# Key half of sine and cosine first, a reordered beginning, and sixteen row buffers

## The edit

Sine and cosine are made in halves, key first, with the squared mean between the second sine and the second cosine. On VectorE the variance and then the bound product stand right behind the scan, and the turned product of a unit moves behind the bound product of the next one. The order of loads, weight turns and folds at the beginning changes, with the restart pattern set in step 1. The expert stage has sixteen row buffers and eight result buffers, in place that the attention stage has finished with, and gathers run ten units ahead.

```diff
# ScalarE, in a step
+                def mean_square():
+                    if has(s, 4, UNITS + 4):
+                        wait(act, var_done, u - 5)
+                        wait(act, proj_mm, 2 * u - 6)
+                        nc.scalar.activation(m_sq[:, (m - 4) % 2, :], pj[:, :, D], ACT.Square, scale=1.0 / D
+                                             ).then_inc(msq_done, 1)
+
                 if has(s, 0, UNITS):
                     p = m % 2
                     wait(act, frac_done, u + 1)
                     wait(act, turned_done, u - 1)
                     wait(act, sine_part_done, u - 1)
                     nc.scalar.activation(frac_abs[:, :, :], frac[:, p], ACT.Abs).then_inc(abs_done, 1)
-                    nc.scalar.activation(trig[:, p, 1], frac[:, p], ACT.Sin, scale=TWO_PI).then_inc(trig_done, 1)
-                    wait(act, abs_done, u + 1)
-                    nc.scalar.activation(trig[:, p, 0], frac_abs[:, :, :], ACT.Sin, scale=-TWO_PI,
-                                         bias=halfpi[:, 0:1]).then_inc(trig_done, 1)
-                if has(s, 4, UNITS + 4):
-                    wait(act, var_done, u - 5)
-                    wait(act, proj_mm, 2 * u - 6)
-                    nc.scalar.activation(m_sq[:, (m - 4) % 2, :], pj[:, :, D], ACT.Square, scale=1.0 / D
-                                         ).then_inc(msq_done, 1)
+                    for n in range(2):
+                        nc.scalar.activation(trig[:, p, 1, n], frac[:, p, n], ACT.Sin, scale=TWO_PI
+                                             ).then_inc(trig_done, 1)
+                        if n == 1:
+                            mean_square()
+                        wait(act, abs_done, u + 1)
+                        nc.scalar.activation(trig[:, p, 0, n], frac_abs[:, n], ACT.Sin, scale=-TWO_PI,
+                                             bias=halfpi[:, 0:1]).then_inc(trig_done, 1)
+                else:
+                    mean_square()
# VectorE, in a step
-                if has_final:
-                    wait(dve, ve2_done, u - 6)
-                    wait(dve, msq_done, u - 4)
-                    nc.vector.scalar_tensor_tensor(out=var2[:, (m - 5) % 2, :], in0=pj[:, :, D + 1], scalar=1.0 / D,
...
+                if s == 1:
+                    set_restart()
                 if had_unit:
                     wait(dve, v_mm, u)
-                    wait(dve, trig_done, 2 * u)
+                    wait(dve, trig_done, 4 * u - 2)
+                    wait(dve, memory_done, u - 1)
                     nc.vector.scalar_tensor_tensor(
                         out=bound[:, :, :], in0=ps[2].unsqueeze(1).to_broadcast([P, 2, HALF]),
...
+                if has(s, 2, UNITS + 2):
+                    wait(dve, retr_done, u - 3)
+                    wait(dve, memory_done, u - 1)
+                    wait(dve, trig_done, 4 * u - 4)
+                    nc.vector.tensor_tensor(turned[f][:, 0, :], memory[:, 0, :], trig[:, f, 0, 1, :], ALU.mult
+                                            ).then_inc(turned_done, 1)
+                if s is None or s >= 0:
+                    low_tokens(k, m, s)
# (statistics, final rows, fraction and scan stand here as before)
+                if has(s, 4, UNITS + 4):
+                    wait(dve, ve2_done, u - 5)
+                    wait(dve, msq_done, u - 3)
+                    nc.vector.scalar_tensor_tensor(out=var2[:, m % 2, :], in0=pj[:, :, D + 1], scalar=1.0 / D,
+                                                   in1=m_sq[:, m % 2, :], op0=ALU.mult, op1=ALU.subtract
+                                                   ).then_inc(var_done, 1)
...
-                if had_unit:
-                    wait(dve, retr_done, u - 2)
-                    wait(dve, memory_done, u)
-                    nc.vector.tensor_tensor(turned[p][:, 0, :], memory[:, 0, :], trig[:, p, 0, 1, :], ALU.mult
-                                            ).then_inc(turned_done, 1)
# TensorE, ahead of its steps
             turn_weight(0)
-            turn_weight(1)
-            fold(0)
             pe.wait_ge(vec_in, 16 * 8)
             pe.transpose(ps[4][:, 0:16], vec_rows[:, :], ident[0:16, 0:16]).then_inc(vec_mm, 1)
...
+            fold(0)
+            turn_weight(1)
+            pe.wait_ge(vec_done, 2)
+            fold_bias(0)
+            transposes(-1, 5, -3)
             fold(1)
+            fold_bias(1)
+            transposes(-1, 6, -2)
+            pe.wait_ge(fold_done, 1)
             turn_weight(2)
...
# GpSimd, expert stage
-            for n in range(-5, EXPERT_UNITS + 3):
-                ahead, behind = n + 5, n - 3
+            for n in range(-10, EXPERT_UNITS + 3):
+                ahead, behind = n + 10, n - 3
                 if ahead < EXPERT_UNITS:
-                    wait(pool, rope_done, ahead - 7)
+                    wait(pool, rope_done, ahead - 15)
                     nc.gpsimd.indirect_dma_start(
-                        out=xg[:, ahead % 8, :], out_offset=None, in_=xn_rows,
+                        out=xg[:, ahead % 16, :], out_offset=None, in_=xn_rows,
...
-                        in_=xp[:, behind % 4, :], in_offset=None, compute_op=ALU.add).then_inc(scattered[behind % 4], 16)
+                        in_=xp[:, behind % 8, :], in_offset=None, compute_op=ALU.add).then_inc(scattered[behind % 8], 16)
# VectorE, expert stage
-                    wait(dve, scattered[u], 16 * (2 * k + (m - 3) // 4))
+                    wait(dve, scattered[(m - 3) % 8], 16 * (2 * k + (m - 3) // 8))
```

More of the change, by code:

```diff
@@ L122, in build @@
         frac = sb("frac", [P, 2, 2, HALF])
-        frac_abs = sb("frac_abs", [P, 2, HALF])
-        trig = sb("trig", [P, 2, 2, 2, HALF])
-        bound = sb("bound", [P, 2, HALF])
+        wide = sb("wide", [P, 12 * HALF])
+        trig = wide[:, 0:8 * HALF].rearrange("p (s c n t) -> p s c n t", s=2, c=2, n=2)
+        frac_abs = wide[:, 8 * HALF:10 * HALF].rearrange("p (n t) -> p n t", n=2)
+        bound = wide[:, 10 * HALF:12 * HALF].rearrange("p (n t) -> p n t", n=2)
         retr = sb("retr", [P, 2, FC, HALF])
@@ L188, in build @@
         dve_passed, pool_passed = sem("dve_passed"), sem("pool_passed")
-        wt_mm, wt_done, vec_mm, vec_done, fold_mm, fold_done, w_hi_done, split_done = [sem(n) for n in
-            ("wt_mm", "wt_done", "vec_mm", "vec_done", "fold_mm", "fold_done",
+        wt_mm, wt_done, vec_mm, vec_done, fold_mm, bias_mm, fold_done, w_hi_done, split_done = [sem(n) for n in
+            ("wt_mm", "wt_done", "vec_mm", "vec_done", "fold_mm", "bias_mm", "fold_done",
              "w_hi_done", "split_done")]
@@ L211, in build @@
             "wr_col_done")]
-        gathered = [sem(f"gathered{i}") for i in range(8)]
-        scattered = [sem(f"scattered{i}") for i in range(4)]
+        gathered = [sem(f"gathered{i}") for i in range(16)]
+        scattered = [sem(f"scattered{i}") for i in range(8)]
         (xg_mm, xg_hi_done, xg_lo_done, wx_hi_done, wx_lo_done, qkv_mm,
@@ L247, in has, with run_expert_rounds @@
             return s is None or lo <= s < hi
+        def run_expert_rounds(eng, step):
+            for i in range(-5, 16):
+                step(i // 16, i % 16, i)
+            with eng.Fori(1, E - 1) as k:
+                for m in range(16):
+                    step(k, m, None)
+            for i in range(EXPERT_UNITS - 16, EXPERT_UNITS + 3):
+                step(i // 16, i % 16, i)
         def run_expert_steps(eng, step):
@@ L275, in copy_batch @@
                 sp.dma_start(xn_batches[b][:, D:GROW], rope).then_inc(rope_in, 16)
-            for h in range(2):
-                load_x(h, h)
+            load_x(0, 0)
             for n, v in enumerate((bk, bq, bkp, bqp, bv, phase_scale, ln_g, ln_b)):
@@ L282, in _ @@
             sp.dma_start(wr_nat[:, :], Wr).then_inc(wr_in, 16)
-            for h in range(2, 4):
+            for h in range(1, 4):
                 load_x(h, h)
@@ L291, in step @@
                         sp.wait_ge(lg_out[half], 32 * NB)
-                    sp.wait_ge(trig_done, 2 * UNITS)
+                    sp.wait_ge(trig_done, 4 * UNITS)
                     for part, place in enumerate((lg, gate)):
@@ L333, in _, with transposes @@
             K_BANK, Q_BANK, V_BANK, LG_BANK = ps[0], ps[1], ps[2], ps[5]
+            def transposes(k, m, s):
+                u = 8 * k + m
+                if has(s, -3, UNITS - 3):
+                    slot, i = (m + 3) // 2 % 4, (m + 3) % 2
+                    wait(pe, xn_done, 2 * u + 8)
+                    wait(pe, lo_done, u + 3)
+                    for t in range(2):
+                        for c in range(2):
+                            mm = pe.transpose(tp_cols[:, c, :, t], xn_sb[:, slot, 2 * i + t, c * P:(c + 1) * P],
+                                              ident[:, :])
+                    mm.then_inc(tp_mm, 1)
             def step(k, m, s):
@@ L338, in step @@
                 if s == 0:
-                    pe.wait_ge(fold_done, 1)
```

(136 more changed lines are left out.)

17 lines of the change are left out of this document (6 added, 11 removed).

## The computation

```python
# x: (16, 1024, 256); float32 throughout
xn = _layernorm(x)
return x + attn(xn) + ffn(xn)

def attn(x):
    key, value, query = x @ Wk.T + bk, x @ Wv.T + bv, x @ Wq.T + bq
    kp = tanh(key @ Wkp.T + bkp) * phase_scale
    qp = tanh(query @ Wqp.T + bqp) * phase_scale
    br, bi = value * cos(kp), value * sin(kp)
    mem_real, mem_imag = cumsum of br, bi within chunks of 64 tokens
    retrieved = (mem_real * cos(qp) + mem_imag * sin(qp)) / sqrt(256)
    return x + _layernorm(retrieved, ln_g, ln_b) @ Wo.T + bo

def ffn(X):                     # 8 experts, each takes 128 of 1024 tokens of each batch
    logits = sigmoid(X @ Wr.T)
    topk_vals, topk_I = top_k(logits per expert, 128)
    Xg = rows of X at topk_I
    Q, K, V = split(Xg @ Wqkv[e]); rope on Q and K
    A = softmax(Q @ K.T / sqrt(128) where topk_I[i] >= topk_I[j])
    out[topk_I] += (A @ V * topk_vals) @ Wo[e]
```

## Baseline

| | before |
|---|---|
| median of 3 runs | 1043.75 us (1041.84 to 1043.8) |
| profiled execution's time, its span | 1043.02 us, 1041.3 us |
| busy over the span: PE, DVE, ACT, POOL | 83%, 85%, 67%, 73% |
| 52 to 260 us (attention), busy of 208 us: PE, DVE, ACT, POOL | 194.56, 199.03, 188.42, 170.76 us |
| 800 to 1000 us (experts), busy of 200 us: PE, DVE, ACT, POOL | 174.27, 155.32, 111.62, 162.20 us |
| chain that ended last, largest shares | POOL scatter 18%, POOL gather 11%, issue 7%, DVE 5% |
| first key matmul of the attention stage starts | 23.30 us |
| ScalarE activation of 256 and of 386 columns (L615, L609), mean | 383 ns, 492 ns |
| sine and cosine of a step, 1024 columns each (L567, L569) | 1.04 us, 1.14 us |

### Profiler output for the unedited kernel

How to read it: one execution, slowest core, us unless ns; L and a number is a source line. 1 busy time by engine, 2 the same in 40 slices (tenths; PEclk the granted TensorE clock), 3 DMA queues, 4 the chain that set the end, 5 groups by cost and what they waited for, 6 DMA issues and landing times. The chain is left out here.

```text
span 1041.3 us, 17792 instructions
## 1 busy us (share of the span) xinstructions
PE 868.1 (83%) x4670; PEld 700.3 (67%) x4670; DVE 883.7 (85%) x2334; ACT 701.9 (67%) x1595; POOL 763.2 (73%) x748
## 2 busy tenths in 40 slices
PE   6899999999999999999974019888888888888884
PEld 4567777777777777777753019777777777777773
DVE  5699999999999999999988968877777777777774
ACT  4889998999999989999850006555555555555552
POOL 2378888888888888888771025888888888888885
PEclk8999999999999999999976559999999999999998
DMA  9567777877767877865461414555555555555554
GB/s 310 162 178 180 174 158 171 199 199 170 183 147 180 203 170 179 199 121 110 84 143 21 141 42 77 97 99 97 96 97 97 99 96 98 99 97 96 97 97 58
DMA packets 80743, 138.35 MB, mean 133 GB/s; under 512 B 23849, under 2 KB 61250, under 8 KB 80450
## 3 DMA queue, kind: packets, MB, share of 16 engines
q0 software_dynamic: 35840, 73.42, 42.8%
q1 hardware_dynamic: 43234, 62.94, 18.6%
q10 hardware_dynamic: 1632, 1.57, 0.5%
HBM read 69.75 MB, written 91.23 MB: 155 GB/s over the span
## 5 line engine op out<-in xcount | busy, mean ns | idle before, releaser
L1005 POOL DMA_INDIRECT out_x<-trig,row_ids x128 | 203.6, 1591 | 46.3 <-issue 37.8
L353 PE MATMUL kq_banks<-xn_split,w_split 128*128 128x512 f32 x768 | 196.0, 404 | 3.6 <-DVE frac L748 3.6
L999 POOL DMA_INDIRECT trig<-xn_rows,row_ids x128 | 129.1, 1009 | 77.7 <-DVE row_ids L832 38.9
L462 PE MATMUL kq_banks<-xn_split,w_split 128*128 (+1 forms) x768 | 168.2, 354 | 0.2 <-ACT sq_area L609 0.2
L353 PEld LDWEIGHTS kq_banks<-xn_split,w_split 128*128 128x128 f32 x768 | 140.8, 190 | 33.5 <-issue 4.6
L387 PE MATMUL proj_banks<-wo_c,retr 128*128 128x257 f32 x512 | 144.0, 408 | 19.5 <-DVE row_area L688 19.5
L756 DVE TENSOR_TENSOR_SCAN w_nat<-bank,bound 128x1024 f32<-128x1024 bf16 x64 | 146.1, 2283 | 0.4 <-POOL w_nat L945 0.4
L368 PE MATMUL bank<-xn_split,w_split 128*128 128x512 f32 x384 | 106.1, 411 | 29.1 <-DVE bound L718 29.1
L462 PEld LDWEIGHTS kq_banks<-xn_split,w_split 128*128 128x128 f32 x768 | 129.8, 190 | 0.6 <-ACT sq_area L609 0.6
L615 ACT ACTIVATE w_split<-kq_banks 128x256 fp32r<-128x256 f32 x128 | 49.0, 383 | 113.4 <-PE kq_banks L485 113.4
L368 PEld LDWEIGHTS bank<-xn_split,w_split 128*128 128x128 f32 x384 | 67.2, 188 | 73.1 <-DVE bound L718 61.6
(11 more groups left out here) (130 smaller groups left out, 2188.4 us busy)
## 6 DMA issues: line engine op xcount, KB each, us to landing
out_x<-row_area POOLq DMA_DIRECT2D x64, 512.0 KB, 6.2
x_sb<-in_L_attn_x SPq DMA_DIRECT2D x32, 512.0 KB, 3.6
xn_rows<-row_area SPq DMA_DIRECT2D x32, 512.0 KB, 3.4
xn_rows<-rope_rows SPq DMA_DIRECT2D x16, 384.0 KB, 11.2
row_area<-in_L_ffn_Wqkv SPq DMA_DIRECT2D x8, 384.0 KB, 6.0
trig<-xn_rows,row_ids POOLq DMA_INDIRECT x128, 3.0
out_x<-trig,row_ids POOLq DMA_INDIRECT x128
logit_rows<-lg_sb SPq DMA_DIRECT2D x64, 16.0 KB
```

The lines of the kernel that those rows point to most:

```text
L353: mm = pe.matmul(bank[:, :], w_split[:, n, c, wp, f * P:(f + 1) * P], part[:, j, c, :], start=(g + c == 0), stop=(g + c == 3))
L462: mm = pe.matmul(ps[1][:, 0:QW], xg_split[:, m % 2, xpart, c * P:(c + 1) * P], w_cur[:, row + c, wp, :], start=(g + c == 0), stop=(g + c = ...
L999: nc.gpsimd.indirect_dma_start(out=xg[:, ahead % 8, :], out_offset=None, in_=xn_rows, in_offset=bass.IndirectOffsetOnAxis(ap=row_ids[:, ah ...
L1005: nc.gpsimd.indirect_dma_start(out=out_rows, out_offset=bass.IndirectOffsetOnAxis(ap=row_ids[:, behind:behind + 1].bitcast(U32), axis=0), ...
```

## Forecast, written ahead of the run

It took VectorE to bound the attention stage and GpSimd the expert stage. 1043.75 + 14.4 (steps) - 6.3 (experts) - 3 (beginning) = 1049 us, range 1032 to 1058 us.

## Measured

Run time went up by 2.6%.

The changed kernel took 1070.39 us (median of 4 runs, 1068.01 to 1073.04) beside 1043.78 us for the kernel before, a ratio of 1.0261 with an interval of 1.0238 to 1.0284. It is slower by 2.6%.

What follows compares the result with a forecast made beforehand.

Steps and rivals of the forecast that it cites:

- the last steps: Attention stage behind the last scan: no term of its own; the forecast counted only 60 steps at one loss each.
- the length of a step: Attention stage: a step goes from 8.01 to 8.25 us (-0.36 + 0.60), 14.4 us lost over 60 steps.
- the new beginning: Start of the kernel: first key matmul, at 23.3 us, comes forward, an estimated 3 us gained.
- The wait in a step: VectorE, attention step: variance starts 4.14 instead of 4.50 us after the fraction, with about 0.7 us idle before it.
- Experts: Expert stage, GpSimd: five more gathers fill the 7.11 us wait before its first scatter, 6.3 us gained.

## Review

### Why the prediction was wrong

I forecast slower, for the right mechanism, at 1049 us with a range up to 1058 us. It took 1070.39 us. Two terms failed, about equally: the last steps of the attention stage, which I put at nothing and which cost 10.0 us, and the length of a step, where I put a loss of 14.4 us in all and 24.2 us were measured. The gain from the new beginning, put at 3 us, was 0.2 us.

**Main cause.** The loss comes from the order on VectorE between the scan and the bound product. Before, the turned product and then the variance stood there; now the variance follows the scan at once. It takes the squared mean of the same step, which ScalarE makes behind absolute value, first sine, first cosine and second sine. It waits 0.71 us in nearly every step, 43.5 us up to the last scan against 15.0 us before, and the turned product that used to fill this gap now takes 0.60 us elsewhere on the same engine. Behind the last scan the same order adds three waits of 4.4 to 4.5 us and one of 1.6 us. With the variance alone put behind the bound product, all else of the change kept, the kernel took 1024.98 us: 45 us faster than the changed kernel and 1.7% faster than before. With the turned product alone put back behind the scan it took 1036.5 us, and with the whole old order of a step and only the new beginning and row buffers 1034.87 us.

**What an engine's order does.** In one step of the changed kernel the scan ended at 310.57 us and the key's cosine half at 310.60 us, but the bound product began at 311.70 us, behind the waiting variance. By the Trainium skill, Perfetto Trace Analysis, section Tensor Engine Instruction (MATMUL, LD_WEIGHTS), ScalarE, VectorE and GpSimd are "strict FIFO". The trace agrees: the bound product didn't pass the 0.16 us operation ahead of it.

**The wait in a step: right.** I expected the variance 4.14 us after the fraction and some 0.7 us idle. The steps run as a loop with eight in a pass: it was 4.16 us with 0.71 us idle in seven of them, and 4.29 us with 0.84 us idle in the first, where ScalarE began its absolute value 0.14 us later. A half sine took 615 ns on average, where I had put 0.6 us.

**The length of a step: the first term that failed.** I put 8.25 us, 0.24 us more than before, and it was 8.52 us between the 11th and the 51st scan, 0.51 us more. The stretch from bound product to fraction was as expected (3.99 against 3.98 us). Nearly all that is missing lies between variance and bound product, where I had carried over 0.13 us. It was 0.20 us in every second step and 0.42 us in the others, where a small operation that prepares the first layernorm's shift (0.16 us) stands between them, but 0.93 us in the last step of each pass, 0.55 us of it idle. Before the change the shift stood ahead of the turned product, and the end of a pass behind it: both fell into the time in which the variance waited anyway, and the steps took 7.92 to 8.04 us. Now they follow the wait and count, and the steps take 8.35, 8.57 and, at the end of a pass, 9.1 us. No run isolates these two; they are read from the timelines, and what the end of a pass spends its time on stays open.

**The last steps: the second term that failed.** I counted 60 equal steps and looked at no other. In the steps behind the last scan nothing lies between the final rows and the variance, while TensorE projects and ScalarE squares for it; and where the search rounds run, the variance now stands ahead of the next three rounds instead of behind them. The waits for the squared mean there are 15.1 us instead of none; 5.5 us of waits for GpSimd's power mostly vanish (0.7 us), and the stretch is 10.0 us longer. With the variance moved back in these steps only, the kernel took 1059.73 us instead of 1070.39.

**Experts: right in kind, a little small.** I expected 6.3 us from five more gathers in the wait before the first scatter. That wait fell from 7.11 to 0.79 us, just that. The stage became 8.6 us shorter; another 2.9 us is that a gather took 986 ns on average instead of 1009 (128 gathers), 0.55 us is two small waits near the end that are gone, and the end after the last scatter's issue was 1.3 us longer.

**The beginning: put too high.** I estimated a gain of 3 us. The first key matmul did move, from 23.30 to 19.48 us, but the first fraction only from 30.12 to 29.01 us, and the first scan by 0.2 us. Timeline of the kernel after, VectorE ahead of its first fraction:

```profile
27.35 0.69 DVE L701 TENSOR_TENSOR xn_split<-bank,xn_split 128x512 fp32r<-128x512 f32 x1 [2.70 <-ACT xn_split L529]
...
29.01 1.25 DVE L786 SCALAR_TENSOR_TENSOR frac<-tanhs,turns,kq_banks 128x1024 f32<-128x1024 f32 x1
...
37.24 1.28 DVE L786 SCALAR_TENSOR_TENSOR frac<-tanhs,turns,kq_banks 128x1024 f32<-128x1024 f32 x1 [1.68 <-ACT kq_banks L566]
```

ScalarE had rounded the turns for the first fraction at 26.29 us (L566, 25.19 + 1.10), but VectorE stood at the low part of the next tokens, 2.70 us, as ScalarE makes the high part behind other work. Of the 1.1 us that the first fraction gained, 0.9 us went ahead of the second, behind which the first scan stands: it began at 37.24 us, and at 37.45 us before the change. The key's and query's matmuls for it began 1.15 us earlier (30.40 against 31.55 us) but took 4.58 us instead of 3.03. Up to 33 us they ran at a granted clock of 0.50 (1.2 of 2.4 GHz), and TensorE had worked for only 0.63 us in the 5.2 us ahead of them. Before the change the clock was 1.00 there, and 0.50 up to 26 us, in the first such matmuls, which took 4.57 us. With only the beginning and the buffers changed the kernel took 1034.87 us, 8.6 us less than the 1043.48 us beside it, of which 8.3 us lie in the expert stage (417.2 against 425.5 us).

**The sum.** Forecast: +14.4 (steps) - 6.3 (experts) - 3 (beginning) = +5 us. Profiled: +24.2 (steps), +10.0 (last steps), -8.6 (experts), -0.2 (beginning) = +25.4 us.

### What to carry to other kernels

A small operation that waits for another engine belongs behind the large operation that is ready, or behind work that fills the wait: here 0.16 us of work held up a 1.28 us product by 0.7 us in each step. When work is moved out of a gap, look at what the gap was covering, at every small operation and every loop end that hid in it too. And check the last steps of a pipeline on their own: with the large operations gone, the same order can leave a whole chain of other engines uncovered.

### What the runs showed that I had not expected

In the expert stage a new wait appeared that cost nothing. The page of the kernel after has this group: busy time, mean ns of one, and the idle time just before with what ended most of it.

```profile
L950 DVE TENSOR_SCALAR retr<-proj_banks,row_scale 128x256 f32<-128x256 f32 x128 | 61.9, 484 | 42.6 <-DMA out_x<-retr,row_ids 34.2
```

VectorE's scaled result waits 34.2 us in total for earlier scatters to land, with eight result buffers, where with four buffers its idle time ahead of this operation was 18.1 us in all, none of it put down to a scatter. In GpSimd's list a scatter now stands five gathers further back relative to the unit it belongs to, which may be the reason; no run here isolates it. GpSimd issues gathers and scatters with pauses of hardly ever more than 0.3 us and sets the pace of the stage, so VectorE had the time.

Cutting a sine of 1024 columns (1.04 us, begun 0.95 us before the next) into two halves of 0.62 us, begun 0.52 us apart, cost less than 0.1 us for both. By the Trainium skill, VectorE: DVE Perf Modes, section The TRN2 errata, an SBUF-to-SBUF operation on ScalarE takes 224 cycles and one per column at 1.2 GHz, 613 ns for 512 columns by my estimate; the page of the profile has 615 ns for a half sine.
